# Float32 scores on two halves of TensorE's rows, two pairs at a time, and the rows' low parts moved to VectorE

**Profile.** The page is one execution under the profiler, slowest core; times in us unless marked ns, Lnnn a source line. Parts: engine busy times, 40 slices in busy tenths (PEclk is TensorE's granted clock), DMA queues, the critical chain, the costliest instruction groups (busy, mean ns, idle before and its releaser), DMA issues. The chain is left out here.

```text
span 381.2 us, 8666 instructions
## 1 busy us (share of the span) xinstructions
PE 367.4 (96%) x2574; PEld 334.4 (88%) x2574; DVE 255.3 (67%) x753; ACT 292.8 (77%) x553; POOL 283.5 (74%) x281
## 2 busy tenths in 40 slices
PE   6689999999999999999999999999999999998996
PEld 5378998999999989989989999999999788997996
DVE  5988778777687686786787777777875424334532
ACT  1568888889889889888888888898897734784784
POOL 2787888888888888888888888888887340676374
PEclk9989999999999999999999999999999999999999
DMA  8444234544234443235501101011000000000000
GB/s 270 152 153 130 70 124 134 151 136 131 77 110 152 151 130 109 88 128 151 151 21 41 31 30 41 24 38 41 2 1 2 0 2 0 2 3 1 2 2 14
DMA packets 21317, 28.55 MB, mean 75 GB/s; under 512 B 1443, under 2 KB 16692, under 8 KB 21300
## 3 DMA queue, kind: packets, MB, share of 16 engines
q1 hardware_dynamic: 20432, 27.73, 24.1%
q10 hardware_dynamic: 868, 0.61, 0.5%
HBM read 28.20 MB, written 0.13 MB: 74 GB/s over the span
## 5 line engine op out<-in xcount | busy, mean ns | idle before, releaser
L579 DVE TENSOR_TENSOR e_lo<-e_f,e_hi 128x512 fp32r<-128x512 f32 x98 | 68.0, 694 | 71.3 <-ACT e_hi L441 65.9
L383 POOL TENSOR_TENSOR k_rs<-k_ms,minus_half 128x8 f32<-128x8 f32 x49 | 80.5, 1643 | 33.4 <-DVE k_ms L616 33.4
L448 ACT ACTIVATE e_f<-bank,bias 128x512 f32<-128x512 f32 x98 | 66.6, 680 | 13.3 <-PE bank L838 12.7
L441 ACT ACTIVATE e_hi<-e_f 128x512 fp32r<-128x512 f32 x98 | 61.8, 631 | 1.6
L838 PE MATMUL bank<-q_hi,kT_hi 128*128 128x256 f32 x196 | 55.4, 283 | 0.9 <-DVE q_lo L609 0.9
L387 POOL TENSOR_TENSOR kn<-k_sb,k_rs 128x512 f32<-128x512 f32 x49 | 51.1, 1044 | 6.5
L838 PE MATMUL bank<-q_lo,kT_hi 128*128 128x256 f32 x196 | 55.3, 282 | 0.0
L838 PE MATMUL bank<-q_hi,kT_lo 128*128 128x256 f32 x196 | 54.9, 280 | 0.2 <-DVE kT_lo L621 0.2
L480 ACT ACTIVATE x_hl<-xh 128x382 fp32r<-128x382 f32 x49 | 25.7, 524 | 35.3 <-DVE xh L631 34.7
L853 PE MATMUL bank<-wk_hi,xT 128*128 128x256 f32 x196 | 51.2, 284 | 1.2 <-ACT xT L475 1.2
L853 PE MATMUL bank<-wk_lo,xT 128*128 128x256 f32 x196 | 50.9, 282 | 0.0
(11 more groups left out here) (179 smaller groups left out, 964.0 us busy)
## 6 DMA issues: line engine op xcount, KB each, us to landing
x_in<-in_ctx SPq DMA_DIRECT2D x49, 192.0 KB, 2.4
w<-in_L_attn_W SPq DMA_DIRECT2D x8, 1024.0 KB, 5.9
w<-in_L_ffn_W SPq DMA_DIRECT2D x8, 1024.0 KB, 6.0
w<-in_wkvT SPq DMA_DIRECT2D x1, 512.0 KB, 4.3
w<-in_wlkvT SPq DMA_DIRECT2D x1, 512.0 KB, 5.7
w<-in_wqT ACTq DMA_DIRECT2D x1, 256.0 KB, 4.6
woT<-in_woT ACTq DMA_DIRECT2D x1, 256.0 KB, 6.2
x_nat<-in_x SPq DMA_DIRECT2D x1, 128.0 KB, 2.4
```

Source lines behind the costliest of these rows:

```text
L383: gp.tensor_tensor(k_rs[:], k_ms[:], minus_half[:, 0:2 * H], ALU.pow).then_inc(k_rs_ready, 1)
L441: act.activation(e_hi[:, j], e_f32[:, j], ACT.Copy).then_inc(e_hi_ready, 1)
L448: act.activation(e_f32[:, j], S_BANK[j][:], ACT.Exp, bias=b).then_inc(probs_ready, 1)
L579: dve.tensor_tensor(e_lo[:, j], e_f32[:, j], e_hi[:, j].bitcast(F32), ALU.subtract).then_inc(e_split, 1)
```

**Old kernel.**

| | before |
|---|---|
| time, median of 3 runs | 383.23 us (382.45 to 383.33) |
| profiled execution: its time / its span | 383.11 us / 381.2 us |
| granted TensorE clock, mean | 0.996 |
| busy TensorE matmul / weight load | 367.4 us (96%) / 334.4 us (88%) |
| busy VectorE / ScalarE / GpSimd | 255.3 (67%) / 292.8 (77%) / 283.5 us (74%) |

**Computes.**

```python
# x: (1, 128, 256) latents; ctx_768: (1, 12544, 192) context; mask: (1, 12544)
ln = layernorm(_layernorm(x), ln_l_g, ln_l_b)
xn = layernorm(ctx_768, ln_x_g, ln_x_b)
q = ln @ Wq.T                                               # 4 heads of 64
k, v = split(concat([xn @ Wkv.T, ln @ Wlkv.T], axis=1))     # 12544 + 128 rows
qn, kn = rmsnorm(q, qn_g) * 64 ** -0.5, rmsnorm(k, kn_g)
attn = softmax(where(mask, qn @ kn.T, -max))                # for each head
x = x + (attn @ v).reshape(128, 256) @ Wo.T + bo
x = x + top1_experts(layernorm(x))                          # 8 experts, 256 -> 512 -> 256
x = x + top2_experts(layernorm(x))
return x
```

**Modification.** The scores become float32 products over 64 rows: the two heads of a 128-row key tile are taken from rows 0 to 63 and from rows 64 to 127, each against its own 128 query columns, into two banks. The split of keys and queries into high and low parts goes away. Scores of two pairs are made back to back in every second step; values are added one step later (pair s - 4); the rows are normalised and transposed one step earlier. Both transposes share one bank; scores have four. The low parts of the rows are subtracted by VectorE at the end of its step, no longer by GpSimd. The high and low rows are kept in 6 slots instead of 4; loops are unrolled 12-fold (6-fold on TensorE, 4-fold for the loads) instead of 4-fold. Buffers of the stages after the loop are placed in the space of the input ring.

```diff
+KEEP = 6
+UNROLL = 12
...
-        bank = [ctx.enter_context(nc.psum_tensor(f"bank{i}", [P, 512], F32)) for i in range(8)]
+        def psum(name, shape):
+            return ctx.enter_context(nc.psum_tensor(name, shape, F32))
+
+        bank = [psum(f"bank{i}", [P, 512]) for i in range(4)]
+        s_banks = psum("s_banks", [P, 4, 512])
+        bank += [s_banks[:, k] for k in range(4)]
...
-        q_bd = prep(2, 2 * P)
-        q_hi = sb("q_hi", [P, 2, 2 * P], F32R)
-        q_lo = sb("q_lo", [P, 2, 2 * P], F32R)
+        q = sb("q", [P, 2, P])
+        own_kT = prep(2, P)
         e_own = sb("e_own", [P, 512])
...
-        XT_BANK, K_BANK, KT_BANK = bank[2], bank[3], bank[4]
-        S_BANK = [bank[5], bank[6]]
+        T_BANK, K_BANK = bank[2], bank[3]
+        OWN_BANK = [bank[0], bank[1]]
+
+        def place(h):
+            return (h % 2) * 2 + h // 2
...
-                if 0 <= r + 1 < NP:
-                    i = s + 1
-                    gp.wait_ge(x_hi_ready, i + 1)
-                    both = x_hl[:, (r + 1) % RING]
-                    gp.tensor_tensor(both[:, :, A_LO], xh[:, (r + 1) % 2, :, 0:P], both[:, :, A_HI].bitcast(F32), ALU.subtract)
-                    gp.tensor_tensor(both[:, :, DC:DC + CX - 1], xh[:, (r + 1) % 2, :, P:ONE],
-                                     both[:, :, P:ONE].bitcast(F32), ALU.subtract).then_inc(x_split, 1)
...
-            def exponentials(i, j):
-                act.wait_ge(scores_ready, 2 * i + j + 1)
+            def exponentials(i, k, j):
+                act.wait_ge(scores_ready, i + 1)
                 wait_count(act, e_split, 2 * (i - 1) + j + 1)
                 tile = 2 * i + j
                 b = bias[:, tile:tile + 1] if isinstance(i, int) else bias[:, bass.ds(tile, 1)]
-                act.activation(e_f32[:, j], S_BANK[j][:], ACT.Exp, bias=b).then_inc(probs_ready, 1)
+                act.activation(e_f32[:, j].rearrange("p (a n) -> p a n", a=2),
+                               s_banks[:, 2 * k:2 * k + 2, j * 2 * P:(j + 1) * 2 * P], ACT.Exp, bias=b).then_inc(probs_ready, 1)
 
             def step(s, r):
+                if 0 <= r - 4 < NP:
+                    split_probs(s - 4, 1)
                 if 0 <= r - 1 < NP:
                     i = s - 1
                     act.wait_ge(k_in_psum, i + 1)
                     wait_count(act, k_summed, i)
                     act.activation(k_sq[:], K_BANK[:], ACT.Square).then_inc(k_squared, 1)
...
                 if 0 <= r - 2 < NP:
                     i = s - 2
                     act.wait_ge(kT_in_psum, i + 1)
-                    wait_count(act, scores_ready, 2 * i)
-                    act.activation(kT_hi[:].rearrange("p j c n -> p (j c n)"), KT_BANK[:], ACT.Copy).then_inc(kT_hi_ready, 1)
-                if r == NP + 1:
-                    split_probs(s - 3, 1)
+                    wait_count(act, scores_ready, i - 1)
+                    act.activation(kT[:, r % 2].rearrange("p j c n -> p (j c n)"), T_BANK[:], ACT.Copy).then_inc(kT_ready, 1)
                 if 0 <= r - 1 < NP:
                     i = s - 1
                     wait_count(act, kn_ready, i - 1)
                     act.activation(k_sb[:, (r - 1) % 2], K_BANK[:], ACT.Copy).then_inc(k_in_sbuf, 1)
-                if 0 <= r < NP:
-                    act.wait_ge(xT_in_psum, s + 1)
-                    wait_count(act, k_in_psum, s)
-                    act.activation(xT[:].rearrange("p j c n -> p (j c n)"), XT_BANK[:], ACT.Copy).then_inc(xT_ready, 1)
+                if 0 <= r + 2 < NP:
+                    i = s + 2
+                    act.wait_ge(xh_ready, i + 1)
+                    wait_count(act, probs_used, 2 * (i - KEEP) + 2)
+                    act.activation(x_hl[:, (r + 2) % KEEP, :, 0:ONE], xh[:, r % 2], ACT.Copy).then_inc(x_hi_ready, 1)
+                if 0 <= r - 3 < NP:
+                    exponentials(s - 3, (r - 3) % 2, 0)
+                    split_probs(s - 3, 0)
                 if 0 <= r + 1 < NP:
                     i = s + 1
-                    act.wait_ge(xh_ready, i + 1)
-                    wait_count(act, probs_used, 2 * (i - RING) + 2)
-                    act.activation(x_hl[:, (r + 1) % RING, :, 0:ONE], xh[:, (r + 1) % 2], ACT.Copy).then_inc(x_hi_ready, 1)
-                if 0 <= r - 2 < NP:
-                    exponentials(s - 2, 0)
-                    split_probs(s - 2, 0)
-                    exponentials(s - 2, 1)
+                    act.wait_ge(xT_in_psum, i + 1)
+                    wait_count(act, k_in_psum, i - 1)
+                    act.activation(xT[:, (r + 1) % 2].rearrange("p j c n -> p (j c n)"), T_BANK[:], ACT.Copy).then_inc(xT_ready, 1)
+                if 0 <= r - 3 < NP:
+                    exponentials(s - 3, (r - 3) % 2, 1)
...
-            def split_rows(s):
+            def split_rows(s, r):
                 dve.wait_ge(xT_ready, s + 1)
-                dve.tensor_tensor(xT_lo[:], XT_BANK[:].rearrange("p (j c n) -> p j c n", j=2, c=2)[:, :, 0],
-                                  xT[:, :, 0].bitcast(F32), ALU.subtract).then_inc(xT_split, 1)
+                dve.tensor_tensor(xT_lo[:, r % 2], T_BANK[:].rearrange("p (j c n) -> p j c n", j=2, c=2)[:, :, 0],
+                                  xT[:, r % 2, :, 0].bitcast(F32), ALU.subtract).then_inc(xT_split, 1)
 
             def step(s, r):
-                if r == 0:
-                    split_rows(s)
-                if 3 <= r < NP - 1:
-                    dve.wait_ge(x_stats_ready, s + 2)
-                if 0 <= r - 3 < NP:
+                if 4 <= r < NP - 2:
+                    dve.wait_ge(x_stats_ready, s + 3)
+                if 0 <= r - 4 < NP:
                     split_probs(s, 0)
-                if 3 <= r < NP - 1:
-                    aggregates(s + 1, r + 1)
+                if 4 <= r < NP - 2:
+                    aggregates(s + 2, r + 2)
+                if 0 <= r < NP:
+                    split_rows(s, r)
+                if 0 <= r - 4 < NP:
+                    split_probs(s, 1)
                 if 0 <= r - 1 < NP:
                     i = s - 1
                     dve.wait_ge(k_squared, i + 1)
+                    wait_count(dve, k_ms_ready, i)
                     dve.tensor_reduce(k_ss[:], k_sq[:].rearrange("p (g d) -> p g d", d=DH), AX_X, ALU.add).then_inc(k_summed, 1)
...
-                if 0 <= r - 2 < NP:
-                    dve.wait_ge(kT_hi_ready, s - 2 + 1)
-                    dve.tensor_tensor(kT_lo[:].rearrange("p j c n -> p (j c n)"), KT_BANK[:],
-                                      kT_hi[:].rearrange("p j c n -> p (j c n)").bitcast(F32), ALU.subtract).then_inc(kT_split, 1)
...
+                if 0 <= r + 2 < NP:
+                    dve.wait_ge(x_hi_ready, s + 3)
+                    both = x_hl[:, (r + 2) % KEEP]
+                    dve.tensor_tensor(both[:, :, A_LO], xh[:, r % 2, :, 0:P], both[:, :, A_HI].bitcast(F32), ALU.subtract)
+                    dve.tensor_tensor(both[:, :, DC:DC + CX - 1], xh[:, r % 2, :, P:ONE],
+                                      both[:, :, P:ONE].bitcast(F32), ALU.subtract).then_inc(x_split, 1)
...
             def values(s, r, j):
-                if not 0 <= r - 3 < NP:
+                if not 0 <= r - 4 < NP:
                     return
-                i = s - 3
-                first, final = r == 3 and j == 0, r - 3 == NP - 1 and j == 1
-                a_hi, a_lo, b_hl = (x_hl[:, (r - 3) % RING, j, part] for part in (A_HI, A_LO, B_HL))
+                i = s - 4
+                first, final = r == 4 and j == 0, r - 4 == NP - 1 and j == 1
+                a_hi, a_lo, b_hl = (x_hl[:, (r - 4) % KEEP, j, part] for part in (A_HI, A_LO, B_HL))
+                if first:
+                    pe.wait_ge(own_probs, 2)
                 pe.wait_ge(e_hi_ready, 2 * i + j + 1)
...
+            def scored_at(r):
+
+                if r in (2, NP, NP + 1):
+                    return (2,)
+                return (3, 2) if 4 <= r < NP and r % 2 == 0 else ()
+
+            def scores(dst, keys):
+
                 for c in range(2):
-                    for k, (a, b) in enumerate(((hi, q_hi), (hi, q_lo), (lo, q_hi))):
-                        if (c, k) == (0, 2) and split is not None:
-                            pe.wait_ge(split_sem, split)
-                        last = pe.matmul(dst[:, c * 2 * P:(c + 1) * 2 * P], a[:, c], b[:, c],
-                                         start=(k == 0), stop=(k == 2))
+                    for a in range(2):
+                        rows = slice(a * DH, (a + 1) * DH)
+                        last = pe.matmul(dst[a][:, c * P:(c + 1) * P], keys[rows, c], q[rows, c], start=True, stop=True)
                 return last
 
             def step(s, r):
                 if 0 <= r - 1 < NP:
                     i = s - 1
+                    k = (r - 1) % 2
                     pe.wait_ge(xT_ready, i + 1)
                     wait_count(pe, k_in_sbuf, i)
                     for j in range(2):
```

(138 more changed lines are left out.)

56 lines of the change are left out of this document (21 added, 35 removed).

**Effect.** Change in run time: +5.6%.

The changed kernel takes 404.39 us (404.30 to 406.01, 4 runs) against 383.28 us (382.45 to 383.39, 4 runs) for the kernel before: 1.0559 times as long, 95% interval 1.0542 to 1.0576. It is 21 us slower, where 15 us faster was forecast. The profiled execution took 404.3 us and spans 402.4 us.

A forecast was written before the change was run, and what follows sets the result against it. The prediction took TensorE to bound the loop over the 49 pairs: 383 us, less 17 us saved in the loop, plus about 2 us of filling, gives 368 us, with 357 to 389 us in 8 of 10 cases.

The forecast's parts named there:

- the two row halves may overlap fully: Scores in the loop: float32 matmuls on both row halves run at the same time, 0.95 us a pair instead of 1.42.
- the other engines stay below TensorE's step: Loop: ScalarE at 4.88 and VectorE at 4.32 us a step stay below TensorE's 5.33 us.
- small losses: Loop: ScalarE's load, the shared transpose bank, alternating steps and imperfect overlap keep part of 0.47 us, leaving 0.37 us saved.
- TensorE's step was to fall from 5.80 to 5.33 us: Loop: with full overlap, a step loses 1.42 us of old scores and gains 0.95 us of new ones.
- The filling: Ahead of the loop: one more step without values, less the removed splitting of q, gives back about 2 us.
- 17 us were forecast: Loop: 0.37 us saved in each of about 46 full steps, 17 us.
- The way to the other side that was named: Loop: halves do not overlap, a step grows by 0.49 to 6.29 us, about 406 us; slower had chance 0.20.

**Why the prediction was wrong.**

The main cause: the scores of two pairs stand back to back in every second step. With one pair in every step, and all else as changed, the kernel took 380.94 us instead of 404.39. In a step without scores TensorE has 4.44 us of work between one transposition of the keys and the next (5.76 us less 1.32 us that waits cost). ScalarE has the same work to do in either kind of step, and in its fixed order the copy of the transposed keys, the copy of the keys, the rows' high parts, the exponential and the high part of the weights come one after the other before TensorE can begin the next values, 3.94 us after the transposes, while TensorE itself is ready after 3.29 us; the wait for VectorE's low part and a short one for the shared transpose bank fill up the 5.76 us. With one pair in every step the values come 4.5 us after the transposes, and the wait is gone. In the steps with scores ScalarE in turn stands for about 1.0 us until the scores are there. Ten transposes that nobody reads, added to each of 22 such steps, about 22 us of work, lengthened the kernel by 1.6 us: those steps are waiting.

- That the two row halves may overlap fully, at 0.95 us for a pair's scores, was nearly right: it measured 1.00 us.
- That the other engines stay below TensorE's step is the step that failed. It set ScalarE's mean load, 4.88 us a step, against TensorE's mean step of 5.33 us. The steps are not equal, and the short one, 4.44 us of TensorE's work, is below 4.88. The prediction named the alternation but counted it among small losses, 0.10 us a step together with all others; the waits alone cost 0.66 us a step. With the first exponential moved ahead of the key copies ScalarE worked 4.86 us without a gap there, and the kernel took 408.50 us.
- TensorE's step was to fall from 5.80 to 5.33 us; its own work fell only to 5.53 us (two steps of 12.38 us less 1.32, halved). What the sum left out is, for the most part, entering and leaving the row halves, about 0.2 us a visit. With one pair in every step 1.42 us of scores so became 1.29 and the step 5.68 us. Pairing saves 0.15 us a step of that, through half as many visits, and loses 0.66 us.
- The filling was put at 2 us net; it cost 6.2 us. The first values moved from 29.03 to 35.23 us. One step without values was added; and the rows of the second pair are now transposed ahead of the first keys, where they wait 3.85 us for VectorE's split of the first pair's rows, which stand in the same bank, so the first key matmul starts at 19.00 us instead of 15.52. These last two errors do not come from the pairing: with one pair in every step the loop became 8.2 us shorter, where 17 us were forecast, and the filling 8.0 us longer, so that kernel too, at 380.94 us, stays 13 us above the forecast.
- The way to the other side that was named, that the halves do not overlap and the kernel takes 406 us, has nearly the measured time by chance: its reason is refuted by the trace, in which the halves overlap.
- The low parts on VectorE do not explain the loss: with them back on GpSimd the changed kernel took 410.26 us. Nor do float32 halves gain by themselves: put alone into the kernel before they gave 383.99 us and a step of 5.87 us. There the values follow the scores without slack; how much of this came from reporting the scores once a pair instead of once a tile is not shown.

What stays open: a wait of this loop moves on when one link is relieved. Moving the rows' copy and the low parts out of the chain removed the value waits and gave 418.30 us, through a new wait for the split of the transposed rows; which set of links would make the paired order pay is not known. How the 1.32 us divide between ScalarE's order and VectorE's low part was not tested apart.

**What to carry to other kernels.**

Batching work of one engine into every second step makes steps of two lengths; compare the short one, not the mean, with what the other engines must do in it and with the round trip that leads back to that engine. Here the batching saved TensorE 0.15 us of work a step and cost 0.66 us of waits. To find out whether an engine's stretch is work or waiting, add filler to it: about 22 us of filler that cost 1.6 us answered it when two reorderings had only moved the wait.

**What the runs showed of the hardware.**

Float32 matmuls on two row halves ran in half the time of full-array ones, 0.062 against 0.119 us a record, at the full granted clock, and each visit to the halves cost about 0.2 us of changing in and out. VectorE's subtraction of two operands in SBUF took 0.69 us alone but 1.01 us when it began while GpSimd multiplied the keys (in the changed kernel those 0.32 us are as long as the 0.33 us that the value matmul waits for the low part), 1.53 us with the first exponential moved ahead; in the run with the rows' copy moved a 0.42 us subtraction took 1.27 us and GpSimd's 1.04 us multiplication 1.50 us. The Trainium skill (SBUF — State Buffer, Summary: rules for kernel authors) says that such a VectorE operation and a GpSimd one that reads SBUF exclude each other, the later waiting for the earlier; these durations agree in kind, and no run isolates it.
